# Two mixtures of experts regroup their tokens by chosen expert, through DRAM, in blocks of 128 rows

## The chip, the core and the metric

The kernel runs on one core of one Trainium2 chip. The metric is the device time of one execution in microseconds. Engines are named as in the profile: PE is the matrix engine, DVE, ACT and POOL the vector, scalar and general engines, SP the one that issues most DMAs. The core's program is written by hand: each engine has its own instruction list, and semaphores order the engines among each other.

## What is computed

A network of four layers over 1024 tokens (2 x 512) of width 256; each layer is an attention or a scan, then a feed-forward part, each on normalised x and added to x. The change touches the two feed-forward parts that are mixtures of experts, in layer 0 and layer 2:

```python
def _L0_ffn_ref(hidden_states, gate_w, gate_up_proj, down_proj):   # INTER 176, 8 experts, TOP_K 2
    ...
    probs = jax.nn.softmax(logits, axis=-1)
    routing_weights, selected_experts = jax.lax.top_k(probs, TOP_K)
    gu = jnp.einsum('th,eoh->teo', flat, gate_up_proj)
    gate, up = jnp.split(gu, 2, axis=-1)
    act = jax.nn.silu(gate) * up
    expert_out = jnp.einsum('tei,ehi->teh', act, down_proj)
    ...
    out = jnp.einsum('te,teh->th', cw, expert_out)
```

Here cw holds a token's two weights and zeros for the other six experts, so the reference works all experts out for all tokens and drops six of eight. Layer 2's mixture is the same with sigmoid scores, the two weights divided by their sum, an inner width of 640, and two shared experts besides, which every token takes with weight one.

## The kernel before

`PARTS` lists the parts of the four layers; they run one after another, with a barrier of all engines between. `mixture` is the part in question; `layer0_experts` and `layer2_experts` call it with `Experts(8, 8, 176, 4)` and `Experts(8, 10, 640, 5)`: routed, total, inner width, slots.

Every expert runs over all tokens. The work is cut into units: an expert, a chunk of 128 of its inner rows, and a half of the tokens (512). Layer 0 has 8 x 2 x 2 = 32 units, the second chunk of an expert with only 48 rows; layer 2 has 10 x 5 x 2 = 100. Matmuls are done in three passes of values that are split into a high part and a low rest (fp32r), so weights, x and hidden values are each split first: the high copy by ACT (`high_weights` L639, `high_hidden` L790), the subtraction by DVE (`low_weights` L644, `low_hidden` L850). In a unit PE does 12 matmuls of 512 columns for gate and up (L723), ACT the silu (L782), DVE the product (L838) and the product with the tokens' combine weights (L843), and PE, two units later, 12 matmuls of 256 columns for down (L736). These accumulate over all experts in four banks of PSUM, and are added to x once at the end (L866), with the statistics for the next norm behind it (L101, L124).

The combine weights come from the routing at the head of the part (logits, softmax or sigmoid, the two largest by `max` and `match_replace`); L827 takes the kept scores. PE turns them (L748), SP stores them to DRAM and loads them for each expert, broadcast over the partitions. SP also loads the experts' weights, two experts ahead (L662, L664, L667).

Layer 0's attention comes before: SP issues all early loads (L2300), then the stores of the split q and k parts to DRAM (L289) and the loads of heads from there (L299), on which PE's scores (L347) wait.

Of the kernel before, what the change touches and what calls it, by code (L numbers as in the profile page):

```python
# [28 lines left out]
P = 128  # L29
# [131 lines left out]
QTOK = SEQT * BATCH  # L161

# [40 lines left out]
def attention(nc, c, name, q_chunks, k_chunks, v_chunks, w_out, scale, before, bias, band, extra_loads):  # L203
# [77 lines left out]
    with nc.Block() as block:  # L281

        @block.sync
        def _(sp):
# [26 lines left out]
            with sp.Fori(1, TURNS) as hp:  # L311
                for slot in range(2):

                    sp.wait_ge(s["scores_ready"], U * hp - U + QTOK * (slot + 1))
                    load_head(2 * hp + slot, slot)

# [206 lines left out]

def layer0_attention(nc, c):


    class Before(Nothing):
        def tensor(self, pe):
            pe.wait_ge(c.l0_loaded, 80)

    part_memory(c)
# [4 lines left out]
              c.l0_wo, 1.0 / HD ** 0.5, Before(), c.l0_bo, False, lambda sp: early_loads(sp, c))  # L536
# [7 lines left out]
class Experts:  # L544


    def __init__(self, routed, total, inter, slots):

        self.routed, self.total, self.inter, self.slots = routed, total, inter, slots
        self.chunks = [(k, min(P, inter - k)) for k in range(0, inter, P)]  # L550


def mixture(nc, c, name, ex, gate, gate_loaded, gu_dram, down_dram, combine_dram, routing):
# [9 lines left out]
    logits_done, router_step = c.sem(name + "_logits_done"), c.sem(name + "_router_step")  # L563
    exp_wanted, exp_done = c.sem(name + "_exp_wanted"), c.sem(name + "_exp_done")
    combine_ready, combine_turned = c.sem(name + "_combine_ready"), c.sem(name + "_combine_turned")
    ones_set, combineT_ready = c.sem(name + "_ones_set"), c.sem(name + "_combineT_ready")
    combine_stored = c.sem(name + "_combine_stored")
    combine_loaded = [c.sem(name + f"_combine_loaded{s}") for s in range(2)]
    x_high, x_split = c.sem(name + "_x_high"), c.sem(name + "_x_split")
    weights_high, weights_split = c.sem(name + "_weights_high"), c.sem(name + "_weights_split")  # L570
    hidden_high, hidden_split = c.sem(name + "_hidden_high"), c.sem(name + "_hidden_split")
    weights_loaded = [c.sem(name + f"_weights_loaded{s}") for s in range(2)]
    gate_up_done, silu_done = c.sem(name + "_gate_up_done"), c.sem(name + "_silu_done")
    act_times_up, hidden_ready = c.sem(name + "_act_times_up"), c.sem(name + "_hidden_ready")
    down_done, x_added = c.sem(name + "_down_done"), c.sem(name + "_x_added")

    E, EX, chunks = ex.routed, ex.total, ex.chunks
    NCH = len(chunks)
    DMAS = 2 + (1 if chunks[-1][1] != P else 0)
    c.xn = c.part_sb("xn", [P, NT, D])  # L580
    w = Work(c.part_sb("work", [P, MIX_WORDS]), MIX_WORDS)
    logits = w.take(NT, E)
    probs = w.take(NT, E)
    top = w.take(NT, 8)
    rest = w.take(NT, E)
    combine = w.take(NT, E)
    rowmax = w.take(1, NT)[:, 0, :]
    rowsum = w.take(1, NT)[:, 0, :]
    combineT = w.take(1, TOK)[:, 0, :]
    silu = w.take(2, 512)  # L590
    product = w.take(2, 512)
    hidden = w.take(2, 512)
    Y = c.bank[4:8]


    ring = c.part_sb("ring", [P, 2, RING_WORDS])
    combine_b = c.part_sb("combine_b", [P, 2, TOK])
    x_parts = c.part_sb("x_parts", [P, 2, DC, TOK], F32R)
    hidden_parts = c.part_sb("hidden_parts", [P, 2, 2, 512], F32R)

    CW = 2 * DC * P + D
# [11 lines left out]
    def raw_weights(ch, half):  # L613

        s, (row, rows) = ch // NCH, chunks[ch % NCH]
        if half == 0:
            gu = ring[:, s, 0:GU].rearrange("p (k m n) -> p k m n", k=DC, m=2)
            return gu[:, :, :, row:row + rows]
# [1828 lines left out]
```

## Time and profile before

| what | value |
|---|---|
| runs of the kernel | 1812.68, 1813.63, 1819.66 us, median 1813.63 |
| the profiled execution, first to last instruction | 1817.4 us (no other time of it is recorded) |
| PE busy | 1530.0 us (84%), granted clock 0.912 in the mean |
| DVE, ACT, POOL busy | 1030.9 (57%), 770.6 (42%), 182.1 us (10%) |
| DMA | 72.61 MB, mean 40 GB/s |

The profile is of one execution. Busy times count arithmetic, not waits nor the issue of DMAs. The granted clock is a share of TensorE's full 2.4 GHz; its lower level is 1.2 GHz, 0.5. Times of the trace are counted from the first instruction.

### The profile page before, as it was taken

What the parts mean: (1) busy time and instruction counts of PE and PEld (TensorE: products, weight loads), DVE (VectorE), ACT (ScalarE), POOL (GpSimd) and SP (SyncE); (2) the same over time, 40 slices, a digit from 0 to 9 for tenths busy, and PEclk for the clock granted to TensorE, in tenths of its full rate; (3) what the DMA queues carried; (4) which work ended last, traced back from release to release, by engine and by line L of the source; (5) the groups of instructions that cost most, each with busy time, mean ns of one, the idle gap of its engine ahead of it and who ended that gap; (6) DMA issues with size and microseconds to landing.
All of it is one profiled execution on the core that took longest, in us unless ns stands there. A gap on an engine that the chain in (4) does not pass through costs nothing. (4 is left out here: it accounts for less than half of the span.)

```text
span 1817.4 us, 27427 instructions
## 1 busy us (share of the span) xinstructions
PE 1530.0 (84%) x9332; PEld 1198.5 (66%) x9332; DVE 1030.9 (57%) x2283; ACT 770.6 (42%) x1782; POOL 182.1 (10%) x566
## 2 busy tenths in 40 slices
PE   5577779989876857767799999999969999999967
PEld 3454457763545724445578888888857888878756
DVE  5678655557575658898456666666653333323334
ACT  3677533325313336676244333433334333333323
POOL 0000000000253000000000000000003333333110
PEclk9899889979796876797699999999988999999998
DMA  7211021100000012110221111111020000000000
GB/s 237 83 56 51 20 84 48 59 1 1 1 1 1 0 49 80 46 46 35 87 73 63 56 56 55 55 55 55 1 116 1 1 1 1 0 0 1 1 1 24
DMA packets 32453, 72.61 MB, mean 40 GB/s; under 512 B 3555, under 2 KB 14179, under 8 KB 30581
## 3 DMA queue, kind: packets, MB, share of 16 engines
q1 hardware_dynamic: 32372, 71.57, 11.2%
q8 instruction: 47, 0.77, 0.2%
q14 instruction: 34, 0.27, 0.0%
HBM read 64.15 MB, written 7.41 MB: 39 GB/s over the span
## 5 line engine op out<-in xcount | busy, mean ns | idle before, releaser
L723 PE MATMUL bank<-layer_experts_x_parts,yer_experts_weight_parts 128*128 128x512 f32 (+1 forms) x1584 | 388.7, 395 | 2.4 <-ACT layer_experts_work L774 2.4
L723 PEld LDWEIGHTS bank<-layer_experts_x_parts,yer_experts_weight_parts 128*128 128x128 f32 (+1 forms) x1584 | 278.9, 182 | 72.2 <-ACT layer_experts_work L774 3.0
L736 PEld LDWEIGHTS bank<-yer_experts_weight_parts,yer_experts_hidden_parts 128*128 128x128 f32 (+1 forms) x1584 | 205.7, 190 | 21.8 <-DVE yer_experts_hidden_parts L850 6.9
L736 PE MATMUL bank<-yer_experts_weight_parts,yer_experts_hidden_parts 128*128 128x256 f32 (+1 forms) x1584 | 212.3, 283 | 5.6 <-DVE yer_experts_hidden_parts L850 5.6
L357 PE MATMUL bank<-ident,layer_attention_work 128*128 128x128 f32 x640 | 147.0, 336 | 82.4 <-DVE layer_attention_work L476 52.9
L838 DVE TENSOR_TENSOR layer_experts_work<-bank,layer_experts_work 128x512 f32<-128x512 f32 (+1 forms) x132 | 91.1, 690 | 184.2 <-ACT layer_experts_work L782 184.2
L357 PEld LDWEIGHTS bank<-ident,layer_attention_work 128*128 128x128 f32 x640 | 81.5, 162 | 147.6 <-ACT layer_attention_work L420 71.6
L782 ACT ACTIVATE layer_experts_work<-bank 128x512 f32<-128x512 f32 (+1 forms) x132 | 78.7, 596 | 185.5 <-PE bank L723 185.5
L430 ACT ACTIVATE layer_attention_work<-bank 128x128 f16<-128x128 f32 (+3 forms) x256 | 112.0, 437 | 94.4 <-PE bank L367 93.5
L790 ACT ACTIVATE yer_experts_hidden_parts<-layer_experts_work 128x512 fp32r<-128x512 f32 (+1 forms) x132 | 83.5, 633 | 155.1 <-DVE layer_experts_work L843 155.1
L470 DVE TENSOR_REDUCE layer_attention_work<-bank 128x1 f32<-128x128 f32 (+3 forms) x256 | 125.0, 488 | 41.4 <-PE bank L350 36.2
L1906 PEld LDWEIGHTS bank<-layer_attention_kv,layer_attention_probs 128*128 128x128 f32 x1024 | 133.1, 191 | 16.0 <-issue 5.2
L1955 ACT ACTIVATE layer_attention_probs<-bank 128x512 f32<-128x512 f32 x128 | 76.4, 597 | 158.5 <-PE bank L1895 156.0
L420 ACT ACTIVATE layer_attention_work<-bank,layer_attention_work 128x128 f32<-128x128 f32 (+3 forms) x256 | 134.4, 525 | 18.7 <-DVE layer_attention_work L470 18.2
L1906 PE MATMUL bank<-layer_attention_kv,layer_attention_probs 128*128 128x129 f32 x1024 | 135.6, 275 | 1.9 <-DVE layer_attention_o_tok L2012 1.6
L1895 PE MATMUL bank<-layer_attention_qT,layer_attention_kT 128*128 128x512 f32 x384 | 129.5, 445 | 1.4 <-DVE layer_attention_kT L1998 1.4
L476 DVE TENSOR_TENSOR layer_attention_work<-bank,layer_attention_work 128x128 f16<-128x128 f32 (+3 forms) x256 | 123.2, 481 | 5.8 <-ACT layer_attention_work L430 3.8
L347 PE MATMUL bank<-layer_attention_big 128*128 128x128 bf16 (+3 forms) x256 | 87.7, 344 | 37.2 <-DMA layer_attention_big<-qk_parts 37.0
L850 DVE TENSOR_TENSOR yer_experts_hidden_parts<-layer_experts_work,yer_experts_hidden_parts 128x512 fp32r<-128x512 f32 (+1 forms) x132 | 91.3, 692 | 36.8 <-ACT yer_experts_hidden_parts L790 31.5
L843 DVE TENSOR_TENSOR layer_experts_work<-layer_experts_work,layer_experts_combine_b 128x512 f32<-128x512 f32 (+1 forms) x132 | 91.3, 692 | 12.2 <-DMA layer_experts_combine_b<-combine_weights 6.6
L367 PEld LDWEIGHTS bank<-layer_attention_qkv,layer_attention_work 128*128 128x128 f16 x1280 | 83.0, 109 | 8.7 <-DVE layer_attention_work L476 2.1
L367 PE MATMUL bank<-layer_attention_qkv,layer_attention_work 128*128 (+1 forms) x1280 | 81.9, 194 | 1.6 <-DVE layer_attention_work L476 1.6
(289 smaller groups left out, 2246.1 us busy)
## 6 DMA issues: line engine op xcount, KB each, us to landing
layer_experts_ring<-in_l_gu SPq DMA_DIRECT2D x10, 1280.0 KB, 5.8
layer_attention_big<-qk_parts SPq DMA_DIRECT2D x128, 96.0 KB
layer_experts_combine_b<-combine_weights SPq DMA_DIRECT2D x18, 512.0 KB, 3.8
layer_experts_ring<-in_l_down SPq DMA_DIRECT2D x10, 640.0 KB, 7.1
qk_parts<-layer_attention_big SPq DMA_DIRECT2D x8, 768.0 KB, 6.3
layer_attention_big<-qk_parts SPq DMA_DIRECT2D x64, 64.0 KB
layer_experts_ring<-in_l_gu SPq DMA_DIRECT2D x8, 352.0 KB, 4.2
layer_attention_wq<-in_l_wq SPq DMA_DIRECT2D x1, 2048.0 KB, 9.8
```

The costliest lines, as they stand in the source:

```text
L357: last = pe.transpose(T_BANKS[k % 2][:, m * P:(m + 1) * P], probs[:, k % 2, m * P:(m + 1) * P], c.ident)
L367: last = pe.matmul(C_BANKS[k // QTOK][:, at:at + PARTS3 * HD], p[:, k % 2, m * P:(m + 1) * P], v_parts[:, b * SEQT + m, bass.ds(h, 1), :, ...
L420: act.activation(probs[:, k % 2, 0:n], S_BANKS[k % 4][:, 0:n], ACT.Exp, bias=negmax[:, k % 4:k % 4 + 1], accum_out=rowsum[:, k // QTOK, b ...
L430: act.activation(hi[:, k % 2, 0:n], T_BANKS[k % 2][:, 0:n], ACT.Copy)\
L470: dve.tensor_reduce(negmax[:, at], S, AX.X, ALU.max, negate=True)\
L476: dve.tensor_tensor(lo[:, k % 2, 0:n], T_BANKS[k % 2][:, 0:n], hi[:, k % 2, 0:n], ALU.subtract).then_inc(s["lo_ready"], 1)
L723: last = pe.matmul(c.bank[2 * (k % 2) + m][0:rows, :], split_weights(ch, 0, a)[:, kk, m, :], x_parts[:, b, kk, half * 512:(half + 1) * 512 ...
L736: last = pe.matmul(Y[t // 2][:, (t % 2) * D:(t % 2 + 1) * D], hidden_parts[0:rows, a, k % 2, q * P:(q + 1) * P], split_weights(k // 2, 1, ...
L843: dve.tensor_tensor(hidden[0:rows, k % 2, :], product[0:rows, k % 2, :], combine_b[0:rows, s, half * 512:(half + 1) * 512], ALU.mult).then ...
L850: dve.tensor_tensor(hidden_parts[0:rows, 1, k % 2, :], hidden[0:rows, k % 2, :], as_f32(hidden_parts[0:rows, 0, k % 2, :]), ALU.subtract)\
L1895: last = pe.matmul(bank[3 + v % 2][:, :], kT[:, b, x, m * P:(m + 1) * P], qT[:, b, y, j, :], start=(p == 0), stop=(p == len(PASSES) - 1))
L1906: last = pe.matmul(O[i // 2][:, i % 2, :], probs[:, v % 4, i * P:(i + 1) * P], kv[:, b, m, L3D:2 * L3D + 1], start=(m == 0 and i % 2 == 0) ...
```

## The change

In both mixtures the routed experts no longer run over all tokens.

- After the two largest scores are known, PE counts with a triangular matrix how many tokens before each one chose the same expert, and DVE works out for each token and choice a slot in a list of 23 x 128 = 2944 rows, in which every expert's tokens begin at a block of 128. 23 blocks hold 2 x 1024 choices however they fall.
- POOL writes the tokens' rows, with ten words of weights and numbers behind, to these slots in DRAM: 16 indirect DMAs (8 tiles of tokens, two choices).
- A loop over the 23 blocks follows, written out. SP reads the block's expert from SBUF (`value_load`), and loads that expert's weights and the block's 128 rows, three blocks ahead. PE turns the rows, and multiplies with rows as the stationary side and weights as the moving one; the hidden values are turned on PE for down. ACT scales y by the row's share, POOL writes y by an indirect DMA to a row of its token and choice. Rows that no token took go to spare rows.
- At the end SP reads the 2 x 1024 rows back, and DVE adds the two choices and x.
- The two shared experts of layer 2 keep the dense units, 20 of them, ahead of the loop.
- Empty slots must hold zeros, so in layer 0's attention POOL clears a block, and SP fills both grouped buffers with it, behind the early loads and ahead of the stores of the q and k parts.
- The weights of layers now lie in one `arena`, which layer 2's mixture and layer 3's attention reuse, and PSUM is one tensor.

```diff
+def layer0_loads(sp, c):
+    early_loads(sp, c)
+    sp.wait_ge(c.blank_ready, 1)
+    for xg in c.xg_dram:
+        sp.dma_start(xg.rearrange("(b p) n -> p b n", p=P), c.blank).then_inc(c.prefilled, 16)
...
+BLOCKS = (CHOICES * TOK + 8 * (P - 1)) // P
+SLOTS = BLOCKS * P
...
+def routing_constants(pool, c):
+    pool.memset(c.blank, 0.0).then_inc(made, 1)
...
+            def load_block_weights(b):
+                e = sp.value_load(block_expert[0:1, b:b + 1], min_val=0, max_val=E - 1)
+                load_weights(SH + b, e)
...
+            sp.wait_ge(scattered, 16 * CHOICES * NT)
+            for b in range(RING):
+                load_rows(b)
...
+            for t in range(NT):
+                for choice in range(CHOICES):
+                    pool.indirect_dma_start(
+                        out=xg_dram, out_offset=bass.IndirectOffsetOnAxis(place[:, choice, t:t + 1], 0),
+                        in_=rows[:, t, :], in_offset=None, bounds_check=SLOTS - 1)\
+                        .then_inc(scattered, 16)
...
+            for b in range(BLOCKS + 2):
+                if b < BLOCKS:
+                    low_down(pool, SH + b)
+                if b >= 2:
+                    store_y(b - 2)
...
+            turn_rows(0)
+            turn_rows(1)
+            for b in range(BLOCKS):
+                gate_up(b, 0)
+                if b >= 1:
+                    turn_hidden(b - 1)
+                for j in range(1, len(PIECES)):
+                    gate_up(b, j)
+                if b >= 1:
+                    down(b - 1)
+                if b + 2 < BLOCKS:
+                    turn_rows(b + 2)
...
+            for b in range(BLOCKS + 2):
+                if 1 <= b <= BLOCKS:
+                    silu_of(b - 1)
+                if b >= 2:
+                    copy_y(b - 2)
+                if b + 1 < BLOCKS:
+                    high_rows(b + 1)
+                    for kk in range(GU_PIECES):
+                        high_gu(act, SH + b + 1, kk)
+                if 1 <= b <= BLOCKS:
+                    high_hidden(b - 1)
+                if b < BLOCKS:
+                    high_down(act, SH + b)
...
+                if b >= 1:
+                    product_of(b - 1)
+                if b + 1 < BLOCKS:
+                    low_rows(b + 1)
+                    for kk in range(GU_PIECES):
+                        low_gu(dve, SH + b + 1, kk)
+                if b >= 1:
+                    low_hidden(b - 1)
```

The first place where order matters is SP's queue in layer 0's attention. Before, the last early loads are followed by the stores of the parts (qk_parts) and the loads of heads:

```order
L2300 DMA l_fc<-in_l_fc 128x1280
L2300 DMA l_proj<-in_l_proj 128x1280
L289 DMA qk_parts<-layer_attention_big 128x3x1024 x2
L299 DMA layer_attention_big<-qk_parts 48x1x1024 x2
L299 DMA layer_attention_big<-qk_parts 32x1x1024
```

After the change, the same place of SP's queue:

```order
L2692 DMA l_fc<-in_l_fc 128x1280
L2692 DMA l_proj<-in_l_proj 128x1280
L535 DMA grouped_rows<-layer_attention_blank 128x23x266 x2
L290 DMA qk_parts<-layer_attention_big 128x3x1024 x2
L300 DMA layer_attention_big<-qk_parts 48x1x1024 x2
```

The two fills of grouped_rows stand between the loads and the stores. The second place is PE inside layer 2's mixture. Before, from one unit to the next:

```order
L723 MATMUL bank<-layer_experts_x_parts,layer_experts_weight_parts 128x512 x12
L736 MATMUL bank<-layer_experts_weight_parts,layer_experts_hidden_parts 128x256 x12
L723 MATMUL bank<-layer_experts_x_parts,layer_experts_weight_parts 128x512 x12
L736 MATMUL bank<-layer_experts_weight_parts,layer_experts_hidden_parts 128x256 x12
```

After, PE's list in the last blocks of the loop of layer 2, where no rows are left to be turned (before that, two transposes L919 of the rows of block b+2 stand behind each L963):

```order
L938 MATMUL psum<-layer_experts_gu_parts,layer_experts_row_parts 128x512 x6
L953 MATMUL psum<-ident,layer_experts_work 128x128 x5
L938 MATMUL psum<-layer_experts_gu_parts,layer_experts_row_parts 128x512 x6
L938 MATMUL psum<-layer_experts_gu_parts,layer_experts_row_parts 128x256 x6
L963 MATMUL psum<-layer_experts_down_parts,layer_experts_hidden_parts 128x256 x15
```

A step holds gate and up of block b (L938), and the turned hidden values (L953) and down (L963) of block b-1. The third place is ACT in layer 2's loop. Before, the last units are:

```order
L782 ACTIVATE layer_experts_work<-bank 128x512
L790 ACTIVATE layer_experts_hidden_parts<-layer_experts_work 128x512
L782 ACTIVATE layer_experts_work<-bank 128x512
L790 ACTIVATE layer_experts_hidden_parts<-layer_experts_work 128x512
```

After, one step of the loop:

```order
L1042 ACTIVATE layer_experts_work<-psum 128x640
L1064 ACTIVATE layer_experts_work<-psum,layer_experts_work 128x256
L1034 ACTIVATE layer_experts_row_parts<-psum 128x256
L744 ACTIVATE layer_experts_gu_parts<-arena 128x1280 x2
L1052 ACTIVATE layer_experts_hidden_parts<-psum 128x640
L755 ACTIVATE layer_experts_down_parts<-arena 128x1280
```

Silu (L1042), the copy of y (L1064) and the high copies of rows, of the next block's gate and up weights, of the hidden values and of down weights follow each other in each step; before, weights were split once for two units.

## Rows read from the trace of the kernel before

**Rows 1.** Cores: span and mean granted clock.

```profile
core 0: 1817.4 us, clock 0.912
```

**Rows 2.** Timeline: start, duration, engine, line, operation, names, [idle before, releaser].

```profile
229.37 0.36 SPq L662 DMA_DIRECT2D layer_experts_ring<-in_l_gu  x1
394.88 0.64 DVE L124 BATCH_NORM_AGGREGATE mv<-stats 128x2 f32<-128x6 f32 x8 [0.90 <-PEq L2395]
889.79 0.36 SPq L662 DMA_DIRECT2D layer_experts_ring<-in_l_gu  x1
910.45 1.03 PE L748 MATMUL bank<-ident,layer_experts_work 128*8 128x128 f32 x8
920.55 0.62 PE L736 MATMUL bank<-yer_experts_weight_parts,yer_experts_hidden_parts 128*128 128x256 f32 x3 [2.08 <-DVE yer_experts_hidden_parts L850]
1335.68 0.64 DVE L124 BATCH_NORM_AGGREGATE mv<-stats 128x2 f32<-128x6 f32 x8 [0.91 <-PEq L2395]
```

**Rows 3.** Stretches: length, busy (count) of PE, PEld, DVE, ACT, POOL; clock, DMA, GB/s.

```profile
920.00:1326.00 406.00, 405.45 (x2328) 357.87 (x2329) 248.23 (x390) 159.15 (x291) 0.00 (x0) 1.00 0.14 50
700.00:800.00 100.00, 69.86 (x657) 47.98 (x656) 87.68 (x232) 66.76 (x207) 0.00 (x0) 0.78 0.13 47
800.00:888.00 88.00, 63.47 (x498) 43.77 (x493) 64.37 (x172) 47.56 (x145) 0.00 (x0) 0.75 0.07 27
```

**Rows 4.** Timeline of PE in layer 2's dense units.

```profile
1298.28 2.91 PE L723 MATMUL bank<-layer_experts_x_parts,yer_experts_weight_parts 128*128 128x512 f32 x12
1301.02 1.60 PE L736 MATMUL bank<-yer_experts_weight_parts,yer_experts_hidden_parts 128*128 128x256 f32 x12
1302.46 2.91 PE L723 MATMUL bank<-layer_experts_x_parts,yer_experts_weight_parts 128*128 128x512 f32 x12
```

**Rows 5.** Timeline of PE: transposes in layer 0's attention.

```profile
206.16 0.63 PE L357 MATMUL bank<-ident,layer_attention_work 128*128 128x128 f32 x4
218.13 0.38 PE L392 MATMUL bank<-ident,layer_attention_work 128*128 128x128 f32 x2
```

**Rows 6.** Groups and single copies of ACT and DVE: busy and mean ns, or start and duration.

```profile
L790 ACT ACTIVATE yer_experts_hidden_parts<-layer_experts_work 128x512 fp32r<-128x512 f32 x100 | 63.3, 633 | 113.1 <-DVE layer_experts_work L843 113.1
L644 DVE TENSOR_TENSOR yer_experts_weight_parts<-layer_experts_ring,yer_experts_weight_parts 128x256 fp32r<-128x256 f32 x50 | 20.9, 418 | 0.0
L850 DVE TENSOR_TENSOR yer_experts_hidden_parts<-layer_experts_work,yer_experts_hidden_parts 128x512 fp32r<-128x512 f32 x100 | 69.3, 693 | 25.1 <-ACT yer_experts_hidden_parts L790 20.5
218.55 0.38 ACT L445 ACTIVATE layer_attention_work<-bank 128x256 f32<-128x256 f32 x1 [1.44 <-PE bank L392]
1335.66 1.27 ACT L1639 ACTIVATE ttention_ternary_scratch<-l_fc 128x1280 f32<-128x1280 f32 x1 [6.64 <-PEq L2395]
```

**Rows 7.** POOL: an early memset, and the group of its longest plain operation.

```profile
1.69 0.52 POOL L2333 MEMSET band<- 128x512 f32 x1
L1399 POOL TENSOR_TENSOR layer_mlp_up_parts<-l_up,layer_mlp_up_parts 128x1024 fp32r<-128x1024 f32 x2 | 4.7, 2354 | 3.3 <-ACT layer_mlp_up_parts L1450 3.3
```

**Rows 8.** The page: GB/s by slice, queue (share of span), DMAs (KB, us to landing).

```profile
GB/s 237 83 56 51 20 84 48 59 1 1 1 1 1 0 49 80 46 46 35 87 73 63 56 56 55 55 55 55 1 116 1 1 1 1 0 0 1 1 1 24
q1 hardware_dynamic: 32372, 71.57, 11.2%
layer_experts_ring<-in_l_gu SPq DMA_DIRECT2D x10, 1280.0 KB, 5.8
out_x<-x SPq DMA_DIRECT2D x2, 512.0 KB, 2.9
```

**Rows 9.** Timeline, head of layer 0's attention: SP's queue and PE.

```profile
23.71 0.44 SPq L2300 DMA_DIRECT2D l_proj<-in_l_proj  x1
26.62 3.83 SPq L289 DMA_DIRECT2D qk_parts<-layer_attention_big  x2
47.84 0.26 PE L347 MATMUL bank<-layer_attention_big 128*128 128x128 bf16 x1 [7.70 <-DMA layer_attention_big<-qk_parts]
```

**Rows 10.** Timeline of DVE: the kept scores in layer 0's routing.

```profile
246.26 0.23 DVE L827 TENSOR_TENSOR layer_experts_work<-layer_experts_work 128x64 f32<-128x64 f32 x1
```

More of the change, by code:

```diff
@@ L755, in _ @@
-            pe.wait_ge(x_split, NT // 2)
-            turns(pe, step)
-            for back in (2, 1):
-                down(TURNS - 1, NU - back)
+                last.then_inc(unit_down, 1)
+            if SH:
+                pe.wait_ge(xs_split, NT // 2)
+                for k in range(NU):
+                    unit_gate_up(k)
+                    if k == 1:
+                        count()
+                        pe.wait_ge(counts_read, 1)
+                    if k >= 2:
+                        unit_down_of(k - 2)
+                for k in (NU - 2, NU - 1):
+                    unit_down_of(k)
+            else:
+                count()
@@ L800, in _ @@
-            turns(act, step)
-            high_hidden(TURNS - 1, NU - 1, NU)
+            if SH:
+                for g in range(NT // 2):
+                    cols = slice(g * 256, (g + 1) * 256)
+                    act.wait_ge(f.xnT_ready, g + 1)
+                    act.activation(x_parts[:, 0, :, cols], c.xnT[:, :, cols], ACT.Copy)\
+                        .then_inc(xs_high, 1)
+                for kk in range(GU_PIECES):
+                    high_gu(act, 0, kk)
+            routing.scalar(act, exp_wanted, exp_done, probs)
@@ new lines, in _ @@
+            for k in range(NU):
+                if k >= 1:
+                    unit_high_of(k - 1)
+                unit_silu_of(k)
+                s, at = divmod(k, PER)
+                if at in (3, 4):
+                    high_gu(act, s + 1, at - 3)
+                if at == 5 and s + 1 < SH:
+                    high_down(act, s + 1)
+            if SH:
+                unit_high_of(NU - 1)
+                act.wait_ge(unit_split, NU)
+            else:
+                for kk in range(GU_PIECES):
+                    high_gu(act, 0, kk)
@@ L876 @@
+            for q in range(NT // 2):
+                for t in (2 * q, 2 * q + 1):
+                    tile_stats(dve, c, t, x_added, q + 1)
 class SoftmaxRouting:
@@ L1798, in layer3_attention @@
     wo = c.part_sb("wo", [P, L3H, D])
-    wk = c.part_sb("wk", [P, DC, L3KV * L3D])
-    wv = c.part_sb("wv", [P, DC, L3KV * L3D])
+    free = Work(c.arena.tensor, c.arena.size)
+    wk = free.take(DC, L3KV * L3D)
+    wv = free.take(DC, L3KV * L3D)
     qT = c.part_sb("qT", [P, 2, 2, L3R, SEQ], F32R)
```

794 lines of the change are left out of this document (535 added, 259 removed).

## The prediction

> **What bounds the kernel now.** I first read the clock line of the cores [rows 1]: the profiled execution spans 1817.4 us, 3.8 us over the median of the runs shown (1813.63). The sum below is made against 1817.4, and 3.8 is taken off at the end. The stage marks [rows 2] then cut out the two mixtures: from the first expert load to the last statistics of the stage, layer 0's takes 229.4 to 394.9, 165.5 us, and layer 2's 889.8 to 1335.7, 445.9 us. Together that is a third of the span. In the table of stretches [rows 3] PE is busy 405.45 of 406 us between 920 and 1326 at a granted clock of 1.00, while DVE is busy 248 and ACT 159. So layer 2's mixture is bound by matmul work. The timeline inside it [rows 4] shows the beat: 12 matmuls of gate and up (2.91 us), 12 of down (1.60, partly overlapped), one unit each 4.18 us. The units of layer 0 have the same matmuls. Work taken from PE here comes straight off the span, until something else sets the beat.
>
> **Matmul work.** Layer 2 had 100 units of 4.18 us, 418 us. It keeps 20 for the shared experts and gets 23 blocks. By rows 4 a matmul with 512 columns takes 0.243 us (2.91/12) and one with 256 takes 0.133 (1.60/12). A block has 12 of 512, 21 of 256, and seven transposes of 0.16 (0.63/4) [rows 5]: 2.91 + 2.79 + 1.1 = 6.8 us. Layer 0 had 32 units (134 us); its 23 blocks have six matmuls of 352 columns (0.17 each, by scale), six of 256 and four transposes: 1.0 + 0.8 + 0.6 = 2.4 us. Matmul work falls from 552 us to 84 + 156 + 55 = 295.
>
> **What a block's beat will be.** What is new is that each block splits its own weights into high and low halves, and turns its own rows and its hidden values. In the new order, transposes of the rows of block b+2 stand last in PE's step, and from there one ring closes: high copy of the rows (ACT), two high copies of gate/up, two low halves (DVE), low half of the hidden values, the down matmuls, the next row transposes. Durations are scaled from the copies of before [rows 6]: the ACT copy of 128x1280 at L1639 took 1.27; ACT's 128x256 took 0.38; DVE took 0.418 for 256 columns and 0.693 for 512, thus 1.07 ns a column and 1.50 for 1280, 0.83 for 640. For layer 2 the ring is 0.38 + 2x1.27 + 1.73 (the second low half, behind its high half by 0.23) + 0.83 + 15x0.133 + 0.38 = 7.9; I take **8.0 us**. The others stand below that: ACT has silu 0.70, y 0.38, rows 0.38, weights 3x1.27 and hidden 0.74 (0.633 for 512 columns, scaled by 0.83 ns), 6.0 us; DVE about 5.1; PE 6.8. POOL's low half of the down weights, 2.9 by scale from the 2.35 of 128x1024 [rows 7], and a store stay under it. Loads are 1280 + 640 + 128 KB in and 128 out, 2.2 MB; queue q1 moved 71.57 MB in 11.2% of the span [rows 8], 351 GB/s, so 6.3 us. For layer 0 the ring is 0.38 + 2x0.49 + 0.55 + 0.56 + 0.80 + 0.38 = 3.65; with hand-overs between five engines, **4.2 us**. The bounds are PE's floor (6.9 for layer 2; 3.65 for layer 0's ring) and what a side queue could make of it, below.
>
> **Layer 0 attention.** Two fills of the grouped buffers, 2944 rows of 266 words, 6.27 MB, now stand in SP's queue ahead of the stores of the q and k parts. Before, the last early load was issued at 23.71, the stores at 26.62 and the first score matmul ran at 47.84 after 7.70 us of waiting for those parts [rows 9]. At 351 GB/s the fills take 17.8 us, and nothing on PE runs meanwhile but the projections. So **+18 us**; 10 if part of it lies beside the projections, which end 7.70 before 47.84 [rows 9], 26 if the fills move at the 237 GB/s of the page's first slice [rows 8]. SP's new wait ahead of them, for POOL's blank block, I cost at nothing: POOL's memset of 512 words took 0.52 [rows 7], so 6118 take 6.2, and POOL is free from about 4.4 while SP issues loads until 24. Were it late, all stores, and with them PE's scores, would be late by as much.
>
> **Layer 0 mixture.** Nothing dense hides the routing here. The mask stands at about 246.3, where the combine weights stood [rows 10]; some 16 more DVE operations of 0.25 bring the slots to 250.3. Then POOL issues 16 scatters. Before has no such operation: the nearest rows are SP's issue of a load at 0.44 [rows 9] and POOL's longest plain operation at 2.35 [rows 7]; I take 1.4 (a scatter works out 128 addresses, but moves only 136 KB), 22.4 us, to 272.7. All the while SP stands in its wait for the last scatter, with the loads of rows behind it, and PE in its wait for these. The landing and the load of the first rows take 2.9 each (the 512 KB transfer [rows 8]), the first transposes and splits 0.38 + 0.38 + 0.42: 279.7. Then 23 x 4.2 = 96.6, and 2 for the block table, to 378; the last block drains in 2.7 (turns, halves, down, copy of y), its store takes 1.4 + 2.9, the 2.1 MB come back in 8 (6.0 at 351 GB/s, 2 to land), DVE adds them in 6 (eight operations like the 0.693 of rows 6), and 0.9 closes the statistics: 400 against 394.9, **+5 us**. With scatters at 0.44 it would be -10, at 2.35 +20.
>
> **Layer 2 mixture.** Here the routing and scatters lie beside the 20 shared units, whose 18 last take 75 us, twice what 16 x 2.35 needs; without that cover they would cost as in layer 0. The mask stands by 910.4, where the combine weights were turned; ten small matmuls and five DVE operations bring PE to its third unit at about 913, and the first down, which waited 2.08 us for the combine weights and ran at 920.55 [rows 2], starts at about 916.5. 18 x 4.18 = 75.2, a last down 3.3 and the adds into x 3.0 bring it to 998. Then 23 x 8.0 = 184: 1182. Drain 4.7, store 4.3, read back 8, adds 6, statistics 0.9, as above: 1206 against 1335.7, **-130 us**.
>
> The arena for weights and one PSUM tensor move no instruction I can find on a waiting engine: 0. The sum is 18 + 5 - 130 = -107: a span of 1710, less 3.8, **1707 us**.
>
> **Two rules beside the rows.** The Trainium skill ("DMA: Bandwidth & Descriptors", section "Anatomy of one DMA — SWDGE (gpsimd) path") gives a DMA issued by GpSimd about 2.0 us fixed, most of it for the receipt of the last byte. If the 16 scatters ran one after another at that, 16 x 2.3 = 37 us, the sum would be 1722 rather than 1707. No run shows yet whether they overlap. A second rule speaks against the change, and stands with its rival below.
>
> **Rivals.**
> Side queues or contention set the beat. POOL has a low half and an indirect store per block in one queue, where a store that waits for y holds back the next low half, and with it PE's down; SP reads the expert's number from SBUF before each load, with the load of rows behind it; and rows, weights and stores share the DMA engines. If the transfers ran at 237 GB/s [rows 8], a layer-2 block would take 9.3 us, +30; scatters at 2.35 add 15: 1752, and 1775 if every layer-2 block lost one more us. I put it at 1740 to 1770. For it: five engines in a ring, where before only three met. Against: the largest loads of before landed in 5.8 us [rows 8], under a block, and there are three buffers.
>
> A quicker ring. If the low halves hide behind the high halves better than I lay them, PE's 6.9 sets layer 2 and 3.65 layer 0: 23 x (1.1 + 0.55) = 38, about 1670. Against it: every link of the ring is an operation in program order.
>
> PE drops to half its clock. Between 700 and 800 us, where PE is busy 70 of 100 us in pieces with waits between, the granted clock is 0.78, against 1.00 in the dense stage [rows 3]. A layer-2 block at 1.2 GHz would have 2 x 6.8 us of PE work, 13.8 with a hand-over: 23 x 5.8 = +133; in layer 0's ring PE's 1.2 double, +27. That gives 1707 + 160 = 1867, or about 1840 if the clock falls for only part of the loops: slower. It decides from a layer-2 block of 12.7 us, 8.0 + 107/23. Against it: a layer-2 block leaves PE only about 1.2 us of waiting, and from 800 to 888, where PE waits more than that, the clock was still 0.75 in the mean [rows 3], half way between its levels.
> The Trainium skill ("TensorE: Matmul & The Clock Gate", section "HAM oscillation — how this bites in real kernels") tells of such a loop: bursts of matmuls with waits between, where each burst starts at the slow clock again. Rows 3 show its beginnings at 0.78.
>
> That the change does nothing is no rival: the blocks are a fixed 23, whatever the routing.
>
> **How the numbers follow.** The likeliest, blocks of 7.3 to 8.8 and layer 0 within its bounds, has 0.52, its own range 1680 to 1735. Side queues have 0.22, the quick ring 0.15, the half clock 0.08, and 0.03 is left around no change. A measurement of this kernel tells about 0.5% (9 us) from no change. Faster is 0.52 + 0.22 + 0.15 = 0.89, same 0.03, slower 0.08. The range goes from the quick ring's 1670 less 2 to 1765, near the top of the side queues' case; outside lie the half clock and the outer tenth of the others.
>
> **What would show it.** Layer 0: a gap of PE of some 18 us more before the first scores, with the fills on the queue; a gap of about 30 us between mask and first block; then blocks at 4.2. Layer 2: the first down near 916 + 18, 18 units at 4.18, and blocks at 8.0 in which PE waits for DVE's low half of the hidden values ahead of the down matmuls. If PE waits for ACT's weights instead, or for a load, or the clock reads 0.5, the beat's theory is wrong. The prediction fails as a whole if layer 2's block is over 10 us, or if the scatters or the read-back cost tens of us more than laid out.

## The result

The changed kernel takes 1712.86 us (median of four runs, 1705.83 to 1716.8) against 1813.51: a ratio of 0.943, interval 0.940 to 0.947. Forecast were 1707 and a range of 1668 to 1765. The profiled execution took 1705.83, with a span of 1704.1; it is the shortest of the four, and the rows below are its rows. The other three are 6 to 11 us longer at a lower mean clock (0.872 to 0.878 against 0.885); no rows show where.

The cores' line and, from the timeline of the changed kernel (columns as in [rows 2]), the marks that answer to [rows 2] and [rows 9]: SP's fills, the first score matmul, the first scatter, the second and the last of the 16, the first transposes of rows, the statistics that end layer 0's mixture, the first expert load of layer 2's, its first down, and its last statistics.

```profile
core 0: 1704.1 us, clock 0.885
```

```profile
24.35 11.58 SPq L535 DMA_DIRECT2D grouped_rows<-layer_attention_blank  x2
66.71 0.27 PE L353 MATMUL psum<-layer_attention_big 128*128 128x128 bf16 x1 [26.78 <-DMA layer_attention_big<-qk_parts]
270.20 1.26 POOL L823 DMA_INDIRECT grouped_rows<-layer_experts_rows,layer_experts_work  x1 [21.05 <-issue]
271.77 0.99 POOL L823 DMA_INDIRECT grouped_rows<-layer_experts_rows,layer_experts_work  x1 [0.30 <-issue]
289.68 0.97 POOL L823 DMA_INDIRECT grouped_rows<-layer_experts_rows,layer_experts_work  x1 [0.30 <-issue]
294.26 0.69 PE L919 MATMUL psum<-ident,layer_experts_work 128*128 128x128 f32 x2 [27.76 <-DMA layer_experts_work<-grouped_rows]
417.16 0.64 DVE L124 BATCH_NORM_AGGREGATE mv<-stats 128x2 f32<-128x6 f32 x8 [1.04 <-PEq L2796]
907.53 0.36 SPq L771 DMA_DIRECT2D arena<-in_l_gu  x1
938.87 1.61 PE L891 MATMUL psum<-layer_experts_down_parts,yer_experts_hidden_parts 128*128 128x256 f32 x12
1222.25 0.64 DVE L124 BATCH_NORM_AGGREGATE mv<-stats 128x2 f32<-128x6 f32 x8 [1.40 <-PEq L2796]
```

Mark by mark against before (a mark is the start of a line): the first scores come 18.9 later (66.71 - 47.84); layer 0's mixture ends 22.3 later, so that it is 3.4 longer; layer 2's begins 17.7 later, the untouched parts between having run 4.5 shorter; and it ends 113.4 earlier, 131.2 shorter. That is the span's 113.3. The sum had 18, 5, 0 and -130.

Inside layer 2's loop one beat reads as follows (timeline of PE, ACT and DVE, changed kernel, lines of the ring and ACT's copy of y, L1064):

```profile
1069.49 0.38 PE L919 MATMUL psum<-ident,layer_experts_work 128*128 128x128 f32 x2
1069.69 0.48 ACT L1064 ACTIVATE layer_experts_work<-psum,layer_experts_work 128x256 f32<-128x256 f32 x1 [2.31 <-PE psum L963]
1070.06 0.38 ACT L1034 ACTIVATE layer_experts_row_parts<-psum 128x256 fp32r<-128x256 f32 x1
1070.33 2.44 ACT L744 ACTIVATE layer_experts_gu_parts<-arena 128x1280 fp32r<-128x1280 f32 x2
1071.63 2.90 DVE L748 TENSOR_TENSOR layer_experts_gu_parts<-arena,layer_experts_gu_parts 128x1280 fp32r<-128x1280 f32 x2 [0.74 <-ACT layer_experts_gu_parts L744]
1074.45 0.82 DVE L1213 TENSOR_TENSOR yer_experts_hidden_parts<-psum,yer_experts_hidden_parts 128x640 fp32r<-128x640 f32 x1
1075.32 2.06 PE L963 MATMUL psum<-layer_experts_down_parts,yer_experts_hidden_parts 128*128 128x256 f32 x15 [1.40 <-DVE yer_experts_hidden_parts L1213]
1077.22 0.38 PE L919 MATMUL psum<-ident,layer_experts_work 128*128 128x128 f32 x2
```

This is the ring that was forecast, and it closes in 7.73 us (1077.22 - 1069.49) where 8.0 were laid out. One link has a neighbour that the forecast did not have in the ring: ACT's copy of y stands ahead of the high copy of the rows and waits for the down matmuls, beside the turning of the rows. Layer 0's loop looks otherwise. Its PE (same view), at three places:

```profile
322.15 0.44 PE L919 MATMUL psum<-ident,layer_experts_work 128*128 128x128 f32 x2 [1.06 <-DMA layer_experts_work<-grouped_rows]
324.83 1.16 PE L963 MATMUL psum<-layer_experts_down_parts,yer_experts_hidden_parts 128*128 128x256 f32 x6 [1.06 <-DVE yer_experts_hidden_parts L1213]
...
343.17 1.17 PE L963 MATMUL psum<-layer_experts_down_parts,yer_experts_hidden_parts 128*128 128x256 f32 x6 [1.07 <-DVE yer_experts_hidden_parts L1213]
347.07 1.17 PE L963 MATMUL psum<-layer_experts_down_parts,yer_experts_hidden_parts 128*128 128x256 f32 x6 [1.07 <-DVE yer_experts_hidden_parts L1213]
350.86 1.17 PE L963 MATMUL psum<-layer_experts_down_parts,yer_experts_hidden_parts 128*128 128x256 f32 x6 [1.06 <-DVE yer_experts_hidden_parts L1213]
...
371.91 0.44 PE L919 MATMUL psum<-ident,layer_experts_work 128*128 128x128 f32 x2 [0.21 <-DMA layer_experts_work<-grouped_rows]
375.51 1.95 PE L963 MATMUL psum<-layer_experts_down_parts,yer_experts_hidden_parts 128*128 128x256 f32 x6 [1.03 <-DVE yer_experts_hidden_parts L1213]
381.30 1.95 PE L963 MATMUL psum<-layer_experts_down_parts,yer_experts_hidden_parts 128*128 128x256 f32 x6 [1.03 <-DVE yer_experts_hidden_parts L1213]
```

Blocks follow each other at 3.8 us in one place and at 5.8 in another; there the same six matmuls take 1.95 instead of 1.17. PE waits five times for rows in this loop (0.88, 1.06, 0.68, 0.38 and 0.21 us), and not each wait is followed by slow matmuls: after the one at 322.15 they still take 1.16. From the first down (302.56) to the last (397.03) 22 steps take 94.5, 4.29 each. The forecast of 4.2 thus met a mean of two things it had not told apart; the experiments take them apart.

### The profile page after: what moved, and what is told of

Read it like the earlier page. It is cut to its first block and busy times, and to the rows that moved or that the text cites. A ratio compares the mean times of both kernels' runs of the same rounds, so it can differ in the third digit from the quotient of the medians.

```text
span 1704.1 us, 24979 instructions
## 1 busy us (share of the span) xinstructions
PE 1262.8 (74%) x7926; PEld 975.4 (57%) x7926; DVE 912.1 (54%) x2108; ACT 773.6 (45%) x1792; POOL 370.3 (22%) x725
## 5 line engine op out<-in xcount | busy, mean ns | idle before, releaser
L363 PE MATMUL psum<-ident,layer_attention_work 128*128 128x128 f32 x640 | 142.1, 327 | 89.9 <-DVE layer_attention_work L482 82.8
L476 DVE TENSOR_REDUCE layer_attention_work<-psum 128x1 f32<-128x128 f32 (+3 forms) x256 | 125.2, 489 | 60.5 <-PE psum L356 55.2
L436 ACT ACTIVATE layer_attention_work<-psum 128x128 f16<-128x128 f32 (+3 forms) x256 | 111.8, 437 | 91.7 <-PE psum L373 90.3
L426 ACT ACTIVATE layer_attention_work<-psum,layer_attention_work 128x128 f32<-128x128 f32 (+3 forms) x256 | 134.2, 524 | 38.2 <-DVE layer_attention_work L476 37.8
L2293 PEld LDWEIGHTS psum<-layer_attention_kv,layer_attention_probs 128*128 128x128 f32 x1024 | 133.2, 191 | 16.1 <-issue 5.2
L2293 PE MATMUL psum<-layer_attention_kv,layer_attention_probs 128*128 128x129 f32 x1024 | 135.7, 276 | 1.9 <-DVE layer_attention_o_tok L2399 1.6
L2282 PE MATMUL psum<-layer_attention_qT,layer_attention_kT 128*128 128x512 f32 x384 | 129.9, 446 | 1.4 <-DVE layer_attention_kT L2385 1.4
L938 PE MATMUL psum<-layer_experts_gu_parts,layer_experts_row_parts 128*128 128x512 f32 (+2 forms) x552 | 126.6, 375 | 1.0 <-DVE layer_experts_gu_parts L748 1.0
L482 DVE TENSOR_TENSOR layer_attention_work<-psum,layer_attention_work 128x128 f16<-128x128 f32 (+3 forms) x256 | 123.6, 483 | 5.5 <-ACT layer_attention_work L436 3.5
L963 PE MATMUL psum<-layer_experts_down_parts,yer_experts_hidden_parts 128*128 128x256 f32 (+1 forms) x483 | 78.8, 309 | 59.0 <-DVE yer_experts_hidden_parts L1213 59.0
L963 PEld LDWEIGHTS psum<-layer_experts_down_parts,yer_experts_hidden_parts 128*128 128x128 f32 (+1 forms) x483 | 65.5, 200 | 74.4 <-DVE yer_experts_hidden_parts L1213 71.0
L938 PEld LDWEIGHTS psum<-layer_experts_gu_parts,layer_experts_row_parts 128*128 128x128 f32 x552 | 95.9, 201 | 11.7 <-DVE layer_experts_gu_parts L748 1.2
L2282 PEld LDWEIGHTS psum<-layer_attention_qT,layer_attention_kT 128*128 128x128 f32 x384 | 66.0, 191 | 19.3 <-issue 10.5
```

The costliest lines, as they stand in the source:

```text
L363: last = pe.transpose(T_BANKS[k % 2][:, m * P:(m + 1) * P], probs[:, k % 2, m * P:(m + 1) * P], c.ident)
L426: act.activation(probs[:, k % 2, 0:n], S_BANKS[k % 4][:, 0:n], ACT.Exp, bias=negmax[:, k % 4:k % 4 + 1], accum_out=rowsum[:, k // QTOK, b ...
L436: act.activation(hi[:, k % 2, 0:n], T_BANKS[k % 2][:, 0:n], ACT.Copy)\
L476: dve.tensor_reduce(negmax[:, at], S, AX.X, ALU.max, negate=True)\
L482: dve.tensor_tensor(lo[:, k % 2, 0:n], T_BANKS[k % 2][:, 0:n], hi[:, k % 2, 0:n], ALU.subtract).then_inc(s["lo_ready"], 1)
L938: last = pe.matmul(gu_out(b, lo, hi), row_parts[:, b % 2, a, kk, :], gu_part(SH + b, w_, kk)[:, lo:hi], start=(n == 0), stop=(n == len(ste ...
```

## The experiments

Parts are measured from one part's first transposes (L141) to the next part's, in the profiled execution of each run; the ratio is to the kernel before, beside it on the same chip. Parts that no edit touches vary too: layer 3's attention took 434.2 to 443.1 us in these profiles. So the readings below go by parts, and not by small differences of the totals.

| kernel | us | ratio, interval | attention 0 | mixture 0 | mixture 2 |
|---|---|---|---|---|---|
| before | 1813.51 | 1 | 220.7 | 165.4 | 445.8 |
| changed | 1712.86 | 0.943, 0.940 to 0.947 | 239.8 | 168.2 | 314.7 |
| e1 fills later | 1711.54 | 0.940, 0.934 to 0.946 | 236.1 | 172.4 | 315.3 |
| e2 hidden first | 1734.39 | 0.953, 0.947 to 0.958 | 243.0 | 186.7 | 314.6 |
| e3 layer 0 dense | 1696.42 | 0.933, 0.927 to 0.939 | 230.9 | 165.3 | 315.9 |
| e4 both | 1725.87 | 0.948, 0.942 to 0.954 | 243.3 | 187.7 | 317.1 |
| e5 rows first | 1679.88 | 0.926, 0.925 to 0.928 | 239.3 | 154.5 | 296.4 |
| e6 turn first | 1666.18 | 0.918, 0.917 to 0.920 | 240.1 | 144.8 | 297.9 |
| e7 fills by POOL | 1699.55 | 0.936, 0.931 to 0.941 | 231.4 | 169.3 | 314.1 |
| e8 all | 1657.32 | 0.914, 0.911 to 0.916 | 232.3 | 143.2 | 296.7 |
| e9 fills elsewhere | 1657.53 | 0.913, 0.910 to 0.917 | 227.5 | 143.4 | 296.2 |
| e10 rows first alone | 1699.84 | 0.938, 0.934 to 0.941 | 239.1 | 157.5 | 315.4 |
| e11 half the scatters | 1712.1 (one run) | | 239.0 | 161.5 | 314.9 |
| e12 weights around | 1639.77 | 0.903, 0.899 to 0.906 | 228.5 | 144.5 | 284.1 |

**e1, fills later.**

```diff
+            if late_loads:            # behind the stores of all parts and heads 0 and 1
+                late_loads(sp)
             with sp.Fori(1, TURNS) as hp:
```

> The two fills of the grouped buffers stand behind the stores of all q and k parts and the first two heads, with SP waiting for them at the end of layer 0's attention; all else as changed. My theory (the fills cost what they add ahead of the first scores, 18.9 us from 47.84 to 66.71): first score matmul back at 48, layer 0's attention shorter by 15 to 19, total about 1695 against 1712.9. Rival (the fills only move: heads 2 and 3 now wait behind 6.3 MB): the attention keeps more than half of the 19 us, total 1704 to 1713.

The rival held: the attention keeps 15.4 of the 19.1 us by which it had grown (236.1 and 239.8 against 220.7). The first score runs at 46.95, but all PE waits for heads together (waits of PE from 42 to 232: total, times, longest), in before, changed and e1:

```profile
PE bank L347 <- DMA layer_attention_big<-qk_parts: 24.4, 9, 7.7
```

```profile
PE psum L353 <- DMA layer_attention_big<-qk_parts: 43.4, 9, 26.8
```

```profile
PE psum L357 <- DMA layer_attention_big<-qk_parts: 43.5, 10, 25.3
```

The waits for heads are as long as in the changed kernel; they have moved from head 0 to the next pair. **e7, fills by POOL**, spreads them instead:

```diff
+    for i, (xg, b) in enumerate(pieces):            # 46 pieces of 136 KB
+        pool.wait_ge(scores_ready, (tiles - 8) * (i + 1) // len(pieces))
+        pool.dma_start(xg[b * P:(b + 1) * P, :], c.blank[:, b, :]).then_inc(c.prefilled, 16)
```

> The changed kernel with the two fills cut into 46 pieces of one block and issued by POOL, one after every two to three score tiles of layer 0's attention, instead of two whole fills by SP. My theory (the fills cost time since they stand in one queue ahead of parts and heads, not by their bytes): layer 0's attention returns to 221 to 224 from 239.8, total about 1695. Rival (the bytes themselves delay the heads, as e1 seems to say): 232 or more, total above 1704.

The attention lies between the two theories, at 231.4: more than half of the fills' price stays even in another queue, with the nine waits for heads at 31.5 us in sum against 24.4 before: the first is shorter (5.35 against 7.70), the others are about 1 us longer each. **e9** takes layer 2's fill out of the attention altogether and starts layer 0's at 11 us:

```diff
+    fill(pool, c, c.blank, 0)                       # POOL, as soon as the block is blank
+                fill(pool, c, blank, 1)             # POOL, behind its work in layer 1's mlp
```

> As e6, with the two fills moved apart: layer 0's buffer is filled by POOL in one DMA as soon as its block is blank, at 11 us, beside the early loads; layer 2's in layer 1's feed-forward part, where the DMA queues are idle. My theory after e1 and e7 (the heads of layer 0's attention pay for every byte that moves beside them, whichever queue it stands in): layer 0's attention 221 to 227 against 232 to 240, total 1645 to 1655. Rival (the early loads and the stores of the parts pay instead): 232 or more, total about 1658 or above.

The attention is just above the range given, at 227.5; now SP's last early load goes out at 31.85 instead of 23.87, and the first head waits 15.3. The other fill cost nothing that shows: layer 1's feed-forward part, where it now runs, takes 85.3 us, against 85.4 in e8. The total, 1657.53, is above the range given and is not told apart from e8's. So in this attention one fill of 3.1 MB costs 7 us here and 10 in e3 below, and two cost 11 to 19, by where they stand; no place tried was free.

**e2, hidden first.**

```diff
                     high_rows(b + 1)
+                high_hidden(b - 1)
                     high_gu(act, SH + b + 1, kk)     # twice; DVE the same with its low halves
-                high_hidden(b - 1)
```

> In each step of the block loops ACT makes the high copy of the hidden values, and DVE their low half, ahead of the next block's gate and up weights instead of behind them; nothing is added or left out. My theory (a ring through the weight splits sets the 7.73 us of a layer-2 block): the ring falls apart, PE's own work sets the beat, 6.9 to 7.1 us a block, 23 x 0.7 = 16 us less in layer 2, and some 8 less in layer 0 (3.79 to about 3.4), total about 1689. Rival A (the loads set it, 2.2 MB a block): 7.7 stays, total 1705 to 1713. Rival B (ACT or POOL in sum): 7.4 to 7.7, total about 1706.

Wrong in both layers, and the total rises to 1734. In layer 2 (last row of the timeline of PE in e2, below) the wait for the split hidden values is gone, but PE waits at once for the next thing, the rows: SP issues their load behind the down weights', which wait until POOL is done with an older block's low half. The steps are now uneven, 6.5 to 10.5 us, and the 22 from the first down to the last take 170.9 against 166.3 in the changed kernel; the part as a whole takes the same (314.6 against 314.7). In layer 0 the same wait comes in every third to fifth block, and each time blocks at 5.8 us follow (the rows above it; then busy times from 340 to 360, columns as in [rows 3]):

```profile
350.74 1.17 PE L963 MATMUL psum<-layer_experts_down_parts,yer_experts_hidden_parts 128*128 128x256 f32 x6 [1.04 <-DVE yer_experts_hidden_parts L1214]
352.49 0.44 PE L919 MATMUL psum<-ident,layer_experts_work 128*128 128x128 f32 x2 [0.58 <-DMA layer_experts_work<-grouped_rows]
355.79 1.95 PE L963 MATMUL psum<-layer_experts_down_parts,yer_experts_hidden_parts 128*128 128x256 f32 x6 [1.04 <-DVE yer_experts_hidden_parts L1214]
361.57 1.95 PE L963 MATMUL psum<-layer_experts_down_parts,yer_experts_hidden_parts 128*128 128x256 f32 x6 [1.04 <-DVE yer_experts_hidden_parts L1214]
...
1100.28 0.44 PE L919 MATMUL psum<-ident,layer_experts_work 128*128 128x128 f32 x2 [1.26 <-DMA layer_experts_work<-grouped_rows]
```

```profile
340.00:360.00 20.00, 15.27 (x64) 12.19 (x64) 8.46 (x24) 11.42 (x36) 10.01 (x12) 0.67 0.51 156
```

At full clock e2's blocks take 3.75, the changed kernel's 3.79: taking the weights out of the ring shortened next to nothing there. Why the waits for rows are followed by slow blocks each time here, and only at times in the changed kernel, is not shown.

**e4, both.** The edits of e1 and e2.

> e1 and e2 together: fills behind the stores, and hidden values ahead of weights in the block loops. My theory: both gains add, 18 + 24 less than the changed kernel, about 1671. Rival: with a quicker loop the loads or the clock hold it back, 1680 to 1695.

Neither: 1725.87 lies above both, as it inherits e2's loss in layer 0 (187.7).

**e5, rows first**, and **e10, rows first alone**:

```diff
+                load_rows(b)
                 load_block_weights(b)
-                load_rows(b)
```

> As e2, and SP loads a block's rows ahead of its weights instead of behind them, so that the rows no longer stand behind SP's wait for POOL's low half of the down weights. My theory after e2 (in layer 2 the ring through the splits was the first bound, at 7.73, and the late rows the next, at 7.55): layer 2's blocks fall to 6.9 to 7.1, 12 to 15 us less than e2; layer 0 keeps its 3.75 at full clock and 5.8 at half, less the waits for rows, 5 us less. Total about 1716 against e2's 1734. Rival (loads or the sum of ACT bound the block): 7.4 to 7.55 stays, total above 1726.

> The changed kernel with one edit: SP loads a block's rows ahead of its weights; the order of ACT and DVE is left. My theory (in layer 2 the splits are the first bound and the rows the second): layer 2's blocks stay at 7.7, its mixture at 314 us; in layer 0 the waits for rows go, some 5 us, and with them perhaps the stretches at half clock, 10 more. Total 1695 to 1707. Rival (the rows were the bound of both loops, and the new order of e2 brought nothing by itself): layer 2 falls to 7.1 a block as in e5, total about 1690 or below.

Each edit alone leaves layer 2 where it was: e10 at 7.73 (downs at 1086.85 and 1094.58), e2 as told above. Both together give 7.14 (1088.42 to 1095.57). So the ring through the splits and the late rows are two bounds of nearly the same size, and PE's wait is now for the low halves of gate and up (e5, waits of PE from 1010 to 1170; then PE):

```profile
PE psum L938 <- DVE layer_experts_gu_parts L748: 18.8, 22, 1.1
```

```profile
1088.42 0.38 PE L919 MATMUL psum<-ident,layer_experts_work 128*128 128x128 f32 x2
1089.65 1.63 PE L938 MATMUL psum<-layer_experts_gu_parts,layer_experts_row_parts 128*128 128x512 f32 x6 [0.84 <-DVE layer_experts_gu_parts L748]
1095.57 0.38 PE L919 MATMUL psum<-ident,layer_experts_work 128*128 128x128 f32 x2
```

In layer 0 the waits for rows behind the first are gone in both, and from the second or third block on the clock stays at 1.00 nearly to the end. e5's total is 36 us better than its expectation; 27 of them lie in layer 0's mixture, 32 shorter than e2's instead of 5, as the expectation had kept blocks at half clock (e5, busy times of two stretches):

```profile
320.00:340.00 20.00, 14.57 (x86) 11.59 (x86) 11.66 (x34) 15.11 (x50) 12.90 (x16) 1.00 0.74 226
340.00:360.00 20.00, 14.83 (x90) 11.90 (x89) 11.17 (x32) 14.66 (x48) 13.68 (x17) 1.00 0.73 212
```

The changed kernel has 0.83, 1.00 and 0.81 from 320 to 380. With the clock up in both, e10 and e5 differ in layer 0 only by the place of the weights' splits, ahead of the hidden values in e10 and behind them in e5 (PE, e10, then e5):

```profile
341.06 1.16 PE L963 MATMUL psum<-layer_experts_down_parts,yer_experts_hidden_parts 128*128 128x256 f32 x6 [1.07 <-DVE yer_experts_hidden_parts L1213]
344.84 1.17 PE L963 MATMUL psum<-layer_experts_down_parts,yer_experts_hidden_parts 128*128 128x256 f32 x6 [1.07 <-DVE yer_experts_hidden_parts L1213]
```

```profile
342.77 1.16 PE L963 MATMUL psum<-layer_experts_down_parts,yer_experts_hidden_parts 128*128 128x256 f32 x6 [1.03 <-DVE yer_experts_hidden_parts L1214]
346.52 1.18 PE L963 MATMUL psum<-layer_experts_down_parts,yer_experts_hidden_parts 128*128 128x256 f32 x6 [1.03 <-DVE yer_experts_hidden_parts L1214]
```

3.78 against 3.75: the splits of the weights do not set layer 0's beat.

**e6, turn first**: with e5's edits, and in layer 0's loop turn_hidden(b - 1) stands ahead of gate_up(b, 0).

> As e5, and in layer 0's loop PE turns the hidden values of block b-1 ahead of block b's gate and up instead of behind them, so that these matmuls cover the split of the hidden values. My theory after e2 (layer 0's beat is PE's own order: 2.7 us of matmuls and a wait of 1.04 for the split, 3.75, and 5.8 at half clock): the wait goes, ACT's 3.3 us or PE sets the beat, 3.3 to 3.5 at full clock; if the clock stays full, layer 0's mixture falls from e2's 186.7 to about 152, if it stays half, to 5.0 a block, 175. Total 1685 to 1705. Rival (the ring through the weight splits sets layer 0): 3.75 stays, total as e5.

Blocks of 2.9 us (e6, PE), shorter than expected, the wait for the split gone: it was PE's own order, not a ring through the weights. The total, 1666.18, is 19 us below the range given. In this quicker loop two waits for rows come back (1.20 us at 321.97, with two slower blocks behind it, and 0.99 at 342.55, with none), so that the mean from first down to last is 3.15.

```profile
345.40 0.44 PE L919 MATMUL psum<-ident,layer_experts_work 128*128 128x128 f32 x2
347.21 1.16 PE L963 MATMUL psum<-layer_experts_down_parts,yer_experts_hidden_parts 128*128 128x256 f32 x6
348.31 0.44 PE L919 MATMUL psum<-ident,layer_experts_work 128*128 128x128 f32 x2
```

**e8, all**: e6 and e7.

> e6 and e7 together. My theory: their gains add, 1665 to 1690. Rival: a quicker loop is given back by the clock, above 1695.

They add: the attention is 7.8 us shorter than e6's (8.4 between e7 and the changed kernel), and layer 0's mixture stays short (143.2 against 144.8). At 1657.32 the total is below the range given.

**e3, layer 0 dense**: the mixture of before for layer 0, one fill left.

> Layer 0's mixture as before the change (dense, 32 units), layer 2's grouped, one fill instead of two and behind the stores as in e1. My theory (grouping brings layer 0's mixture nothing: 168.2 against 165.4 us): within 6 us of e1, some 3 faster, about 1692. Rival (grouping layer 0 is worth its matmul work, 134 against 55 us, and the routing only hides it): 20 or more slower than e1.

The theory's sign was right, its size was not: 15 us faster than e1 instead of 3. The mixture is 165.3 against 172.4 in e1's and 168.2 in the changed kernel's profile. With one fill fewer the attention is 5.2 shorter than e1's; the other 3 of the 15 us lie in parts that the edit did not touch. Grouping layer 0 as it was done brought nothing, and its fill costs besides; with e6's loop it takes 22 us off the mixture (143.4 in e9), of which e9's fill takes 7 back.

**e11, half the scatters**: `for choice in range(1)`.

> The changed kernel with 8 of the 16 scatters of each mixture: rows of a token's second choice are left out, and the first choice's results are read back in their place; the 23 blocks run as ever. My theory (each scatter holds POOL for 1.28 us, and in layer 0 nothing covers them): the wait of PE for the first rows falls from 27.8 to 17.5 us, layer 0's mixture by 10 us, layer 2's by nothing. Rival (the landing of the last one sets the wait, about 2 us of fixed cost that overlap): the wait falls by less than 4 us.

This kernel leaves the second choices out, so its output is not the network's. The wait for the first rows is 9.5 us shorter, 1.2 for each scatter left out (e11, PE). The mixture is 6.7 shorter and not 10, as its loop is slower (22 steps in 97.2 us against 94.5); layer 2's is the same, as expected.

```profile
283.97 0.69 PE L919 MATMUL psum<-ident,layer_experts_work 128*128 128x128 f32 x2 [18.27 <-DMA layer_experts_work<-grouped_rows]
```

**e12, weights around**:

```diff
                     high_rows(b + 1)
+                    high_gu(act, SH + b + 1, 0)      # layer 2 alone; DVE the same
                 high_hidden(b - 1)
-                    high_gu(act, SH + b + 1, 0)
                     high_gu(act, SH + b + 1, 1)
```

> As e9, and in layer 2's loop the split of the next block's gate and up weights is taken apart: one of its two pieces ahead of the hidden values on ACT and DVE, the other behind them. My theory (after e5 a second ring sets 7.14: first piece of gate and up 1.63, turns 0.7, high hidden 0.7, two high copies 2.4, low half 1.7; with one copy ahead this ring is 6.0, the other 0.38 + 0.38 + 1.22 + 1.73 + 0.83 + 2.0 = 6.5, PE's own work 6.3): 6.4 to 6.6 a block, 12 to 15 us less, total about 1644. Rival (the loads, 2.2 MB a block, hold it at 6.9 or more; or ACT's 6.0 us of copies with their waits): less than 6 us gained.

6.31 a block, a little under the range given, with layer 2's mixture 12.1 us shorter than e9's, and behind its first blocks PE no longer waits in the loop (e12, PE, then its busy times):

```profile
1077.50 0.38 PE L917 MATMUL psum<-ident,layer_experts_work 128*128 128x128 f32 x2
1083.82 0.38 PE L917 MATMUL psum<-ident,layer_experts_work 128*128 128x128 f32 x2
1090.13 0.38 PE L917 MATMUL psum<-ident,layer_experts_work 128*128 128x128 f32 x2
```

```profile
990.00:1140.00 150.00, 141.63 (x900) 123.84 (x898) 112.40 (x115) 121.78 (x155) 114.81 (x46) 1.00 0.81 291
```

The loads, at 291 GB/s here, did not hold it. This is the fastest kernel of the study, 0.903 of before and 73 us under the changed one.

## Why the prediction held, step by step

- **Layer 2's beat** (8.0 forecast, 7.73 measured): right in mechanism and size. The ring through the splits is shown by e10 and e5: with the rows early, moving the hidden values ahead of the weights takes the beat from 7.73 to 7.14, and e12 takes it to 6.31, PE's own work. In the changed kernel's loop PE never waits for a load and the clock is 0.99 (1040 to 1140), so neither rival set it. But the rows behind SP's wait, named in the rival of side queues, were a second bound right behind the first: e2 ran into it and gained nothing. PE's floor was laid out at 6.9 and is 6.31; most of the gap is the seven transposes, priced at 1.1, behind which the next matmuls start after 0.14 (two) and 0.47 (five).
- **Layer 2's head**: the first down came at 938.87, not at about 934.5 (916.5 and the 18 us of the fills). PE waited 4.08 for DVE to read the counts and then ran 12 matmuls in 5.47, where 2.91 stand at full clock [rows 4]; the sum had neither in full. The blocks, 0.27 shorter each, gave back a little more than that.
- **The fills** (+18, measured +18.9): right. The prediction had not asked whether another place in this part would be free; e1, e7 and e9 show that none tried was, and e9 that layer 1's feed-forward part is.
- **The scatters** (1.4 each, measured 1.30 apart, 270.20 to 289.68 in 15 steps): right, and e11 shows that they lie on the path. The Trainium skill ("DMA: Bandwidth & Descriptors", section "Anatomy of one DMA — SWDGE (gpsimd) path") puts about 2.0 us into each such DMA, mostly for the receipt. Here that time appears once, behind the last: 2.5 us from its start at 289.68 until SP issues the row loads at 292.22. It does not add up over the 16.
- **Layer 0's beat** (4.2 forecast, 4.29 measured): this step failed, and its number stood by luck. The prediction named a ring through the weight splits of 3.65 and hand-overs. With the rows early, blocks take 3.78 with the weights in that ring (e10) and 3.75 without (e5); e6 turned two PE steps round as well and 2.9 followed; turning them alone, with the weights left ahead, was not run. The beat was PE's order with an uncovered wait of 1.06, 3.8 in all. Above that the 22 steps took some 11 us more, of which five waits for rows are 3.2 and most of the rest is blocks at the lower clock. The signs that the prediction names against its theory for layer 2's beat, a wait of PE for a load or a clock of 0.5, both showed here in layer 0. The rival of half clock had been priced for whole loops and not for some blocks. The Trainium skill ("TensorE: Matmul & The Clock Gate", section "HAM oscillation — how this bites in real kernels") describes a loop in which every burst of matmuls behind a wait starts at the slow clock. Layer 0's rows agree in part: the same six matmuls take 1.17 or 1.95, and those of 1.95 stand behind waits (371.91), but behind the wait of 1.06 at 322.15 they take 1.16.
- **The tail** of layer 0, from the last down's end at about 399 to 417.8, took 19 where 22 less the last block's part (2.7 at most) were laid out; nothing hangs on it.

Open: why the waits for rows of 0.21 us at 371.91 and 0.68 at 330.46 are followed by slow blocks and those of 1.06 at 322.15 and 0.38 at 356.40 are not. That the waits for rows bring the lower clock is argued from e5 and e10, where both are gone, and not shown wait by wait. Most of the 4.5 us by which the untouched parts ran shorter (3.5) lies in layer 2's attention, which took 243 to 250 us in these runs.

## What to carry to other kernels

In a loop of several engines, write down the ring of program orders that closes one step, link by link, and the second-shortest ring as well: an edit that opens the first gains only as far as the second, which was nothing in e2's layer 2, and can lose, as in e2's layer 0, if blocks at the lower matrix clock follow. A beat that fits in size proves no ring; only an edit to one link does. Bulk transfers that nobody waits for still cost where short transfers are on the path, so move them to a part whose queues are idle.

## What the runs showed of the hardware

- In layer 0 a scatter of 128 rows of 1064 B by POOL holds it for 0.97 us and the next starts 1.28 to 1.30 after, the first aside (1.26 and 1.57); the landing overlaps. In layer 2, beside other transfers, up to 1.32 and 1.63.
- In layer 0's loop the clock stood at either level for whole blocks: 3.8 and 5.8 us. Waits for rows of 0.2 to 1.4 us stood ahead of blocks of 5.8 (changed kernel and e2), others of 0.38 and 1.06 us (changed kernel) and 0.99 us (e6) were not followed by such blocks, and with these waits gone (e5) the clock was 1.00 from 300 to 380.
- Two fills of together 6.3 MB made layer 0's attention 19 us longer when ahead of the heads, 15 when behind the first two, and 11 as 46 pieces between them. One of them, 3.1 MB, cost it 10 us behind the first two heads (e3) and 7 beside the early loads (e9); the other, in layer 1's feed-forward part, left that at 85.3 us against 85.4.
